# One perceiver layer on one core: raw rows into the first projection, context depooling moved among the projections

**Profile.** One profiled execution on the slowest core, in us unless ns is written; L12 is line 12 of the kernel. 1 busy time (PEld: TensorE's weight loads), 2 busy tenths in 40 slices (PEclk: granted clock), 3 DMA queues, 4 the chain that ended last, 5 costly groups with the idle time before them and its releaser, 6 DMA issues.

```text
span 370.4 us, 8928 instructions
## 1 busy us (share of the span) xinstructions
PE 268.8 (73%) x3025; PEld 226.4 (61%) x3041; DVE 257.6 (70%) x688; ACT 189.6 (51%) x395; POOL 217.2 (59%) x199
## 2 busy tenths in 40 slices
PE   0557697657989899898640112599999998999891
PEld 0334465446767677676420000599999897999891
DVE  4997557947889989898748777654757748674530
ACT  0476435116686877867524000346847556584650
POOL 6996349334354554634007950334989898988753
PEclk9988699968999999999955555559999999999996
DMA  8990000630001010110117230104272756726222
GB/s 241 363 385 30 1 1 2 218 124 2 30 30 57 28 57 28 51 36 32 58 57 227 58 113 0 30 28 143 30 257 35 252 108 192 256 40 200 28 30 28
DMA packets 24922, 35.98 MB, mean 97 GB/s; under 512 B 2113, under 2 KB 19521, under 8 KB 24769
## 3 DMA queue, kind: packets, MB, share of 16 engines
q1 hardware_dynamic: 21824, 31.45, 24.9%
q0 software_dynamic: 3072, 4.20, 6.6%
HBM read 29.35 MB, written 6.29 MB: 96 GB/s over the span
## 4 chain that ended last, share of the span: by engine, by line
PE 55%; DVE 21%; issue 12%; POOL 5%; DMA 2%; ACT 1%; DVEq 1%; SPq 0%; ACTq 0%; POOLq 0%
PE bank L1553 10%; PE bank L1393 10%; PE bank L1545 7%; PE bank L1427 5%; PE bank L1404 5%; PE bank L1418 5%; DVE CTX L1141 4%; PE bank L1319 4%; PE bank L1500 3%; DVE CTX L1267 2%; POOL W2l L594 2%; POOL out L624 2%; DMA X<-in_x 2%; PE bank L1327 1%; PE bank L1310 1%
## 5 line engine op out<-in xcount | busy, mean ns | idle before, releaser
L550 POOL TENSOR_TENSOR X<-X,cf 128x512 f32<-128x512 f32 x16 | 16.6, 1039 | 55.9 <-DVE X L1024 45.5
L594 POOL TENSOR_TENSOR W2l<-V,W2h 128x1024 fp32r<-128x1024 f32 x16 | 42.1, 2632 | 1.0 <-ACT W2h L787 1.0
L732 ACT ACTIVATE Ebd<-X 32x512 f32<-32x512 f32 x64 | 40.0, 624 | 3.9 <-DVE X L1049 3.3
L624 POOL DMA_INDIRECT out<-CTX,IDX x16 | 32.8, 2051 | 13.3 <-DVE CTX L1267 11.2
L1545 PE MATMUL bank<-XETf,CTX 128*128 128x256 f32 x128 | 39.9, 394 | 0.0
L1545 PE MATMUL bank<-rounded,W1h 128*128 128x256 f32 x128 | 38.8, 385 | 0.0
L1553 PE MATMUL bank<-W2h,rounded 128*128 128x256 f32 x128 | 37.1, 290 | 1.8 <-POOL W2l L594 1.0
L1553 PE MATMUL bank<-W2l,rounded 128*128 128x256 f32 x128 | 36.0, 282 | 0.0
L1553 PE MATMUL bank<-W2h,HMl 128*128 128x256 f32 x128 | 36.0, 281 | 0.0
L1393 PE MATMUL bank<-rounded,XTh 128*128 128x512 f32 (+1 forms) x128 | 31.0, 366 | 4.4 <-ACT XTh L705 2.8
L1253 DVE TENSOR_TENSOR HMl<-bank,rounded 128x512 fp32r<-128x512 f32 x32 | 22.0, 690 | 17.1 <-ACT rounded L798 16.4
(11 more groups left out here) (209 smaller groups left out, 794.9 us busy)
## 6 DMA issues: line engine op xcount, KB each, us to landing
CTX<-in_w SPq DMA_DIRECT2D x16, 512.0 KB, 6.7
V<-in_w SPq DMA_DIRECT2D x8, 1024.0 KB, 5.6
CTX<-in_ctx SPq DMA_DIRECT2D x4, 1024.0 KB, 12.5
X<-in_x SPq DMA_DIRECT2D x4, 512.0 KB, 7.2
out<-RES SPq DMA_DIRECT2D x16, 128.0 KB, 1.7
x<-RES SPq DMA_DIRECT2D x16, 128.0 KB, 1.8
CTX<-in_b SPq DMA_DIRECT2D x1, 1024.0 KB, 8.8
V<-in_w_qkv SPq DMA_DIRECT2D x1, 768.0 KB, 13.3
```

The source lines that it names most:

```text
L594: nc.gpsimd.tensor_tensor(W2l[:, f, :], W2[:, j, f, :], W2h[:, f, :].bitcast(F32), ALU.subtract).then_inc(w2l_ready, 1)
L624: nc.gpsimd.indirect_dma_start(out[:, :], bass.IndirectOffsetOnAxis(ap=IDX[:, e, h:h + 1], axis=0), Y[:, j, h, :], None, compute_op=ALU.ad ...
L732: last = nc.scalar.activation(Ebd[own, :, b, :], ST[own, :, :], ACT.Copy)
```

**Old kernel.**

- time, median of 3: 372.67 us
- time of the profiled execution: 372.3 us
- its span in the trace: 370.4 us
- TensorE busy: 268.8 us (73%)
- VectorE busy: 257.6 us (70%)
- GpSimd busy: 217.2 us (59%)
- ScalarE busy: 189.6 us (51%)
- first 80 us: TensorE, VectorE, ScalarE, GpSimd busy: 48.3, 56.7, 32.9, 52.4 us

**Computes.**

```python
# x: (64, 32, 256), so 2048 tokens of 256; context: the first 32 of each 257 rows, 512 wide
x = x + xattn(layernorm(x), ctx, lens, W_in, b_in, g_res, g_init)
x = x + attn(layernorm(x), ...)        # 16 heads of 16 within each of 64 sequences of 32
x = x + moe(layernorm(x), ...)         # 8 experts, each picks its 256 best tokens

def xattn(embeds, patches, lens, W_in, b_in, g_res, g_init):
    h = rmsnorm(embeds, g_res) @ W_in.T + b_in
    s = decaying_sum(rmsnorm(patches, g_init)[..., :256])   # along the patches
    return s[plug(lens)] + h                                # each token picks one patch
```

**Patch.** The normalised rows are no longer made. TensorE transposes the raw rows X of tiles 0 to 15 and projects them by weights from which the mean over the input features has been taken: TensorE makes the means by a matrix of 1/256, VectorE subtracts them. The deviation is multiplied in where VectorE reads the projection from PSUM, and x is added in the same instruction. b_in is split into three bfloat16 parts by GpSimd, and a bfloat16 matmul puts it into the bank in front of the depooling matmul. The depooling of tiles 0 to 7 stands two tiles behind the projections of tiles 10 to 15, in banks of its own, and is added by a second instruction of VectorE. On GpSimd the gains of context tiles 8 to 15, which stood among the blocks of tiles 0 to 7, stand behind the weight split and in front of the blocks of tiles 8 to 15. On ScalarE the scaling of context tiles 8 to 11 and 12 to 15 stands behind the normalisation of the first and of the second tile. The roots of the context rows are made in two parts of eight. The transfers come in another order.

The diff, without the declarations and the unchanged lines:

```diff
+        ("rows_of_three", np.broadcast_to(np.isin(p[:, None], (0, 2 * S, 3 * S)), (P, P))),
...
+        early_banks = [bank[b] for b in (4, 5)]
+        def ctx_at(m):
+            return (m + H8) % NT
...
         def attention_steps(eng, step):
...
-            for q in (2, 3):
+            rows_of(0)
+            sp.dma_start(cf[:, :], a["cf"]).then_inc(s_const, 16)
+            sp.dma_start(cols[:, :], a["cols"]).then_inc(s_cols, 16)
+            sp.dma_start(w_in[:, :, :], a["w_in"].rearrange("(c p) e -> p c e", p=P)).then_inc(s_win, 16)
+            for q in range(1, 4):
...
-            sp.dma_start(cf[:, :], a["cf"]).then_inc(s_const, 16)
-            sp.dma_start(w_in[:, :, :], a["w_in"].rearrange("(c p) e -> p c e", p=P)).then_inc(s_win, 16)
-            sp.dma_start(cols[:, :], a["cols"]).then_inc(s_param, 16)
-            sp.dma_start(rows[:, first_rows], a["rows"][first_rows].partition_broadcast(P)).then_inc(s_param, 16)
-            for q in range(2):
-                rows_of(q)
+            sp.dma_start(rows[:, first_rows], a["rows"][first_rows].partition_broadcast(P)).then_inc(s_rows_in, 16)
             for q in range(4):
...
         def _(pool):
+            nc.gpsimd.memset(average[:, :], 1.0 / D).then_inc(average_ready, 1)
...
-            pool.wait_ge(s_param, 32)
-            for q in (2, 3, 0, 1):
-                pool.wait_ge(s_x[q], 16)
-                with pool.Fori(q * QT, (q + 1) * QT) as n:
-                    nc.gpsimd.tensor_tensor(RES[:, n, 0:D], X[:, n, :], row("b_in"), ALU.add).then_inc(xb_ready, 1)
             def gain(tile):
...
-            pool.wait_ge(power_ready, H8)
-            with pool.Fori(0, H8) as n:
-                gain(n)
+            def b_in_rows():
+                b = row("b_in")
+                mid, low = slice(2 * S, P), slice(3 * S, P)
+                nc.gpsimd.tensor_copy(b_in_parts[:, :], b).then_inc(b_in_step, 1)
+                pool.wait_ge(b_in_step, 1)
+                nc.gpsimd.tensor_tensor(b_in_left[:, :], b, b_in_parts[:, :], ALU.subtract).then_inc(b_in_step, 1)
+                pool.wait_ge(b_in_step, 2)
+                nc.gpsimd.tensor_copy(b_in_parts[mid, :], b_in_left[mid, :]).then_inc(b_in_step, 1)
+                pool.wait_ge(b_in_step, 3)
+                nc.gpsimd.tensor_tensor(b_in_left[low, :], b_in_left[low, :], b_in_parts[low, :], ALU.subtract).then_inc(b_in_step, 1)
+                pool.wait_ge(b_in_step, 4)
+                nc.gpsimd.tensor_copy(b_in_parts[low, :], b_in_left[low, :]).then_inc(b_in_ready, 1)
+                pool.wait_ge(b_in_ready, 1)
+            def gains(tiles):
+                for m in tiles:
+                    if m % QT == 0:
+                        pool.wait_ge(power_ready, m + QT)
+                    gain(m)
+            def all_blocks(tiles):
+                for m in tiles:
+                    if m >= LATE:
+                        pool.wait_ge(b_done, m - LATE + 1)
+                    blocks(m, m % LATE)
+            pool.wait_ge(s_rows_in, 16)
+            b_in_rows()
+            pool.wait_ge(s_ctx[0], 16)
+            gains(range(0, H8))
...
             for c in range(DC):
...
-            nc.gpsimd.memset(average[:, :], 1.0 / D).then_inc(wr_ready, 1)
             for c in range(DC):
...
             for c in range(DC):
...
-            pool.wait_ge(power_ready, NT)
...
-            for j in range(2):
-                blocks(j, j)
-                gain(H8 + j)
-            with pool.Fori(1, H8 // 2) as i:
-                for j in range(2):
-                    pool.wait_ge(h_done, 2 * i + (j + H8 - 1))
-                    blocks(2 * i + j, j)
-                    gain(2 * i + (H8 + j))
+            all_blocks(range(0, H8))
             for c in range(DC):
...
-            for m in range(H8, NT):
-                if m >= H8 + 2:
-                    pool.wait_ge(h_done, m + H8 - LATE + 1)
-                blocks(m, (m + 2) % LATE)
-            pool.wait_ge(xh_ready, NT)
+            gains(range(H8, NT))
+            all_blocks(range(H8, NT))
+            pool.wait_ge(a_taken, NT)
...
-            def rows_turned(n, j, first):
-                if not first:
-                    act.wait_ge(h_done, n - 1)
+            def rows_turned(n):
+                if n >= 2:
+                    act.wait_ge(a_done, n - 1)
...
-                nc.scalar.activation(HT[:, j, :, :], bank[j][:, 0:D].rearrange("p (c q) -> p c q", c=DC), ACT.Copy).then_inc(ht_ready, 1)
+                nc.scalar.activation(HT[:, n % 2, :, :], bank[n % 2][:, 0:D].rearrange("p (c q) -> p c q", c=DC), ACT.Copy).then_inc(ht_ready, 1)
             def scaled(m):
+                if m % H8 == 0:
+                    act.wait_ge(rsqrt_ctx, m // H8 + 1)
...
-                nc.scalar.activation(CTX[:, m, 0:D], CTX[:, m, 0:D], ACT.Copy, scale=rr[:, bass.ds(m, 1)]).then_inc(u_ready, 1)
-            act.wait_ge(s_param, 32)
+                nc.scalar.activation(CTX[:, m, 0:D], CTX[:, m, 0:D], ACT.Copy, scale=rr[:, ctx_at(m):ctx_at(m) + 1]).then_inc(u_ready, 1)
+            act.wait_ge(ones_ready, 1)
+            nc.scalar.activation(square[:, 0:1], ones_f[:, 0:1], ACT.Copy)
+            act.wait_ge(s_cols, 16)
...
             for c in range(DC):
...
-            for n in range(H8):
-                rows_turned(n, n % 2, n < 2)
-                for k in range(NT * max(n - 1, 0) // (H8 - 1), NT * n // (H8 - 1)):
-                    power_of(k)
-            act.wait_ge(s_watt, 32)
-            for c in range(DC):
-                nc.scalar.activation(w_qkv[:, c, :], w_qkv[:, c, :], ACT.Copy, scale=col("norm_w", c)).then_inc(watt_ready, 1)
-            act.wait_ge(g_done, 1)
-            nc.scalar.activation(G[:, :], bank[6][:, :], ACT.Copy).then_inc(g_ready, 1)
+            for n in range(NT):
+                rows_turned(n)
+                if n == H8 + 1:
+                    act.wait_ge(g_done, 1)
+                    nc.scalar.activation(G[:, :], bank[6][:, :], ACT.Copy).then_inc(g_ready, 1)
+                if H8 - 4 <= n < H8:
+                    for k in range(2):
+                        power_of(2 * (n - H8 + 4) + k)
+                if n >= H8:
+                    power_of(n)
+                if n in (H8 + 2, H8 + 3):
+                    c = n - H8 - 2
+                    act.wait_ge(s_watt, 32)
+                    nc.scalar.activation(w_qkv[:, c, :], w_qkv[:, c, :], ACT.Copy, scale=col("norm_w", c)).then_inc(watt_ready, 1)
+                if n >= H8 + 2:
+                    scaled(n - H8 - 2)
+            scaled(H8 - 2)
+            scaled(H8 - 1)
             for c in range(DC):
...
-            for n in range(H8, H8 + 2):
-                rows_turned(n, n % 2, False)
-            act.wait_ge(rsqrt_ctx, 1)
-            with act.Fori(0, H8 // 2 - 1) as i:
-                for j in range(2):
-                    scaled(2 * i + j)
-                    rows_turned(2 * i + (H8 + 2 + j), j, False)
-            with act.Fori(H8 - 2, NT) as m:
-                scaled(m)
             def normed(t):
...
+            for m in range(H8, H8 + LATE):
+                scaled(m)
...
+            for m in range(H8 + LATE, NT):
+                scaled(m)
...
-            for n in range(H8):
-                moments_of_x(H8 + n)
-            dve.wait_ge(stat_ready, H8)
-            moments(EPS_X, second)
-            rsqrt(slice(NT + H8, 2 * NT))
-            def xhat(n, tile, j, first):
-                if not first:
-                    dve.wait_ge(xt_done, n - 1)
-                nc.vector.tensor_scalar(XH[:, j, :], X[:, tile, :], mean[:, bass.ds(tile, 1)], rr[:, bass.ds(tile + NT, 1)],
-                                        ALU.subtract, ALU.mult).then_inc(xh_ready, 1)
-            def taken_in(k, tile, part):
-                dve.wait_ge(h_done, k + 1)
-                nc.vector.tensor_tensor(RES[:, tile, 0:D], RES[:, tile, 0:D], part[:, 0:D], ALU.add).then_inc(h_taken, 1)
-            def moments_of(k, tile):
-                dve.wait_ge(h_taken, k + 1)
-                nc.vector.bn_stats(stat[:, tile, :], RES[:, tile, 0:D]).then_inc(stat1_ready, 1)
+            def projected(n):
+                dve.wait_ge(a_done, n + 1)
+                nc.vector.scalar_tensor_tensor(RES[:, n, 0:D], bank[2 + n % 2][:, 0:D], rr[:, NT + n:NT + n + 1], X[:, n, :],
+                                               ALU.mult, ALU.add).then_inc(a_taken, 1)
+            def depooled(m, bank_of_m):
+                dve.wait_ge(b_done, m + 1)
+                if m == 0:
+                    dve.wait_ge(a_taken, H8)
+                nc.vector.tensor_tensor(RES[:, m, 0:D], RES[:, m, 0:D], bank_of_m[:, 0:D], ALU.add).then_inc(b_taken, 1)
+            def moments_of(m):
+                dve.wait_ge(b_taken, m + 1)
+                nc.vector.bn_stats(stat[:, m, :], RES[:, m, 0:D]).then_inc(stat1_ready, 1)
             def halve(w):
...
+            for n in range(H8):
+                moments_of_x(n)
+            dve.wait_ge(mean_done, 1)
```

(171 more changed lines are left out.)

**Forecast.** GpSimd's longer chain was taken to bound the stretch before attention: from the split at 54 us, terms of 20.4 us put the query addition at 74.4 instead of 70.7 us, attention 3.7 us later; forecast 376.4 us, range 371.5 to 381.

**Effect.** The kernel now needs 2.2% more time.

The changed kernel takes 380.54 us (median of four runs, 379.62 to 381.81) against 372.48 us before (four runs, 371.36 to 375.13). The ratio is 1.0224, with a 95% interval of 1.0184 to 1.0263: slower by 2.2%, about 8 us. The profiled execution took 381.81 us, with a span of 380.0 us; it is the slowest of the four, 1.3 us above their median, so differences read from its trace come out somewhat larger than those of the medians.

A forecast was written before the change was run, and what follows sets the result against it.

The forecast's parts named there:

- The halves end 2 to 3 us earlier: Two halves of eight tiles before attention: roots between them end near 42 us, the second half ends 2 to 3 us earlier.
- The mechanism behind it: Between weight split and first query addition: GpSimd's longer chain and late scalings put the addition 3.7 us later.
- The size of it: From the weight split's start at 54 us to the query addition at 74.4 us: terms summing to 20.4 us.
- The eight late blocks: GpSimd's blocks behind the weight split and all eight late gains: put at 3.35 us.
- The last matmul and addition: Behind the four scalings on ScalarE, ahead of the moments: put at 1.0 us.
- the small terms: Others in the sum: split 3.6, gains 5.8, clearing 0.55, product 0.75, normalisation 0.6, scalings 2.0, moments 2.7 us.
- my 74.4 us: Forecast start of the first query addition on VectorE, instead of 70.7 us before the change.
- The other side: Ahead of attention: VectorE's relief and warm TensorE start the split by 48 us; about 370.4 us; faster by over 1%: 0.14.

**Why the prediction was right or wrong.**

**The main cause.** The kernel became slower because the work on the late context (tiles 8 to 15: second roots, gains, scalings, blocks, depoolings) was moved behind the two halves of tiles, where each step waits for another engine. With only this work put back into its old order, and all the rest of the change kept, the kernel took 369.36 us against 371.81 for the kernel before, ratio 0.9937 (0.99 to 0.9974), where the whole change has 1.0224 (1.0184 to 1.0263). That run puts all of these steps back together; it shows the cause as a whole, and not the share of each step.

**The halves end 2 to 3 us earlier: right in direction, too low.** The moments of the early tiles ended at 56.22 instead of 59.72 us, 3.5 us sooner, and GpSimd's weight split began at 52.59 us, 4.1 us sooner, where I had put 54. The roots between the halves came at 40.91 us, where I had said 42.

**The mechanism behind it: right in part.** I had forecast that the gains behind the weight split, and the four scalings behind the second tile's normalisation, would push the first query addition (VectorE's addition that takes the first query projection out of PSUM) back by more than the halves save. It did move, by 10.1 us in the trace. Exchanging only the scalings with that normalisation brought it from 80.75 to 76.30 us and the time to 377.05 us. But I had GpSimd's own list as the path from the split to the first residual product, each step following the last without a wait; in the trace GpSimd idled 5.1 us between its late blocks, and the path ran through VectorE's second roots, ScalarE and TensorE.

**The size of it: wrong, 20.4 us against 28.2 measured from the start of the split to the first query addition.** Three terms were off.

- The eight late blocks were put at 3.35 us, as if nothing held them. They took 8.7 us (61.61 to 70.27). This is the step that failed: 5.3 us. The buffer of blocks, GT, has four slots, so the fifth block waits for the first late depooling, this one for ScalarE's scaling, and this one for the second set of roots, which VectorE made only behind the first norms and the router's columns, at 64.66 us. GpSimd waited 3.29 us ahead of the fifth block. It waited another 1.84 us ahead of the last three, since a depooling at the half clock (1.06 us) frees slots more slowly than a block is made (0.45 us). I had charged nothing for these waits. With the late context back in its old order the eight blocks took 3.44 us. With only the second roots and all late scalings moved forward they still took 7.6 us, as the router's columns then held the first late depooling on TensorE; with TensorE kept busy by twenty more matmuls they took 6.6 us.
- The last matmul and addition were put at 1.0 us and took 2.7 (73.72 to 76.45). The last two depoolings ran at 1.06 us each, at a granted clock of 0.50 (1.2 GHz). The clock was 0.50 from 60 to 70 us, after an idle stretch of 4.23 us; it was back at 1.00 (2.4 GHz) from 70.5 to 73.5 us, and fell again near 73.6 us, after TensorE had waited 1.26 and 0.86 us. With twenty more matmuls in TensorE's idle stretches the clock stayed at 1.00 and the query addition came at 75.94 us.
- Behind the moments of the late tiles VectorE waited 1.68 us more for the first query projection, which before was hidden behind the moments. It started only at 76.56 us and ran at the half clock, for 4.2 us.

These are 8.7 us too little; the small terms were 0.9 us too high, and the split began 1.4 us earlier than I said. That leaves the 6.4 us by which the query addition missed my 74.4 us (80.75). From the query addition to the end both kernels took 299 to 300 us, as said.

In the changed kernel's trace the granted clock goes by what TensorE did before, not by what it does at the moment. It still read 1.00 until 59.5 us, while the engine had idled since 56.0. It read 1.00 again between 70.5 and 73.5 us, where the engine waited for 2.1 us in all, having been busy from 65.3 to 70.2. The Trainium skill, "TensorE: Matmul & The Clock Gate", section "What's actually happening", says that "the default state is throttled, and activity releases the throttle". The traces agree: 0.50 from 65 to 70 us in the changed kernel, 1.00 in the same stretch with the twenty matmuls added.

**The other side.** I named a start of the split by 48 us as the strongest way to a faster kernel. It began at 52.59 us, so this didn't occur. The faster kernel is reached in another way: not by halves that end sooner still, but by leaving the late context where it was.

**What to carry to other kernels.**

When work is taken out of the pipelined part and put behind it, charge it not by its busy time but by the hand-overs between the engines, and look for buffers with few slots in it: eight blocks of 0.45 us took 8.7 us once their slots were freed by the end of the same chain. A change that does two things should be measured in halves: here one half gives 0.6% (0.9937, between 0.3 and 1.0%) and the other takes 2.9% (1.0224 / 0.9937 = 1.029). And where the new order leaves TensorE idle ahead of matmuls on the path, their durations must be taken from rows at the lower clock.

**What the runs showed of the hardware.**

Twenty added matmuls of 256 columns in TensorE's idle stretches made the changed kernel faster: the ratio to the kernel before went from 1.0224 (380.54 us) to 1.0147 (378.18 us), with intervals that overlap a little. The late depoolings fell from 1.06 to 0.60 us each, and the first query projection ran at the full clock instead of the half one.

Some small instructions of VectorE grew beside GpSimd's work. The two small scalings of the router's columns in the changed kernel, with GpSimd at work on the gains until 61.68 us (timeline of VectorE):

```profile
60.25 1.46 DVE L1093 TENSOR_SCALAR router_cols<-w_r,cols 128x8 f32<-128x8 f32 x2
```

Before the change the same two took 0.35 us. Taken one by one they last 0.77 us each and end within 0.1 us of the end of a gain on GpSimd (near 61.0 and 61.7 us). Others show the same pattern. With the late context put back, the cast behind them took 0.65 us and ended with a product of GpSimd at 60.9 us; with the second roots moved forward, where GpSimd idled, the cast took 0.18 us, and the copy ahead of them grew instead, until GpSimd's fourth block ended near 62.1 us:

```profile
61.27 0.90 DVE L1090 COPY router_cols<-w_r 128x16 f32<-128x16 f32 x1
```

It doesn't hold for all small instructions. Those that grew read and write SBUF alone; some twenty that read or write a PSUM bank took 0.15 to 0.19 us each between 56.3 and 60.1 us, beside the same gains. That the one engine waits for the other is argued from these times; no run isolates it. From the two scalings to the last rounding VectorE took 2.3 us in the changed kernel and 1.3 us before the change, and this stands ahead of the second roots, so in the chain.
